# Normalised tiles of the second half in places of their own, and a last tile in two halves

### What is the reference?

```python
def _layernorm(x, axis=-1, eps=1e-5):
    m = jnp.mean(x, axis=axis, keepdims=True)
    v = jnp.var(x, axis=axis, keepdims=True)
    return (x - m) / jnp.sqrt(v + eps)

# x: 2048 x 1024 on each core
def attn(x, W_m, v_vec, W_proj, out_scale):       # x comes in normalised
    M = (rms_norm(x) @ W_m.T).reshape(B, T, 256, 2, 2)
    M = M / maximum(frobenius_norm(M), 1e-6)
    S = prefix_products_along_T(M)                # S[t] = M[t] @ ... @ M[0]
    h = (S @ v_vec).reshape(B, T, 512)
    return x + out_scale * (h @ W_proj.T)

def ffn(x, weight, aux_weight1, aux_weight2, bias):
    h = x @ weight @ aux_weight1 @ aux_weight2
    return jnp.tanh(h + bias)

x = x + attn(_layernorm(x), W_m, v_vec, W_proj, out_scale)
x = x + ffn(_layernorm(x), weight, aux_weight1, aux_weight2, bias)
```

### Which lines change?

The tiles of the second layer from n = 8 on are written to w12, each to a row block of its own, in place of the ring of three in xn; w12 has been read for the last time by the eighth f2 product, and the first such tile waits for that. Each of these tiles has its own semaphore for its transpose, and the wait of ScalarE for the transpose three tiles back is left for tiles 3 to 7 alone. For the last tile (n = 15) TensorE signals after the first 512 columns too, and tanh, the addition and the store each come as two instructions of 512 columns.

```diff
         s1_ready, cast_done, scan_done = sem("s1_ready"), sem("cast_done"), sem("scan_done")
         sq2_ready, r2_ready, xn2_ready = sem("sq2_ready"), sem("r2_ready"), sem("xn2_ready")
         v2_ready = sem("v2_ready")
-        tr = [sem(f"transposed{i}") for i in range(3)]
+        tr = [sem(f"transposed{i}") for i in range(11)]
         y_ready = sem("y_ready")
+        half_full, half_read = sem("half_full"), sem("half_read")
         y_out = [sem(f"y_out{q}") for q in range(NQ)]
         v_step, a_step, g_step = sem("v_step"), sem("a_step"), sem("g_step")
 
...
 
             return (xs[:, SLOT2[q]] if q < 2 else xthird if q == 2 else xlast)[:, jt, :]
 
-        def ring(n):
-
-            return n % 3
+        def xn2(n):
+
+            return xn[:, n % 3, :] if n < 8 else w12[:, n - 8, :]
+
+        def turned2(n):
+
+            return (tr[n % 3], 16 * (n // 3 + 1)) if n < 8 else (tr[n - 5], 16)
 
         def scaled(i):
 
...
                 e.wait_ge(xn2_ready, n + 1)
                 e.dma_start_transpose(
                     out=xnT[:, q % 2, :, 128 * jt:128 * (jt + 1)],
-                    in_=xn[:, ring(n), :]).then_inc(tr[ring(n)], 16)
+                    in_=xn2(n)).then_inc(turned2(n)[0], 16)
 
             def store(q, jt):
+                if q == 3 and jt == 3:
+                    for c in range(2):
+                        e.wait_ge(y_ready, 16 + c)
+                        sl = slice(512 * c, 512 * c + 512)
+                        e.dma_start(out=y_v[q, :, jt // 2, jt % 2, sl],
+                                    in_=xslot(q, jt)[:, sl]).then_inc(y_out[q], 16)
+                    return
                 e.wait_ge(y_ready, 4 * q + jt + 1)
                 e.dma_start(out=y_v[q, :, jt // 2, jt % 2, :],
                             in_=xslot(q, jt)).then_inc(y_out[q], 16)
...
             for jt in range(4):
                 store(3, jt)
             for q in range(NQ):
-                e.wait_ge(y_out[q], 64)
+                e.wait_ge(y_out[q], 80 if q == 3 else 64)
 
 
         def pool_program(e):
...
                 for c in range(2):
                     e.matmul(pair("f", q, jt)[:, 512 * c:512 * (c + 1)], ones[:, :],
                              bias3[:, 512 * c:512 * (c + 1)], start=True, stop=False)
-                e.wait_ge(tr[ring(n)], 16 * (n // 3 + 1))
+                e.wait_ge(*turned2(n))
                 for c in range(2):
                     for g in range(8):
                         mm = e.matmul(pair("f", q, jt)[:, 512 * c:512 * (c + 1)],
                                       xnT[:, q % 2, g, 128 * jt:128 * (jt + 1)],
                                       w123[:, g, 512 * c:512 * (c + 1)],
                                       start=False, stop=(g == 7))
+                    if n == 15 and c == 0:
+                        mm.then_inc(half_full, 1)
                 mm.then_inc(sem_full("f", q, jt), 1)
 
             e.wait_ge(id_in, 16)
...
                 n = 4 * q + jt
                 wait_read(e, "p", q, jt)
                 step(e.activation(nm[:, n:n + 1], xsum[:, n:n + 1], AF.Copy, scale=-1.0 / D))
-                if n >= 3:
-                    e.wait_ge(tr[ring(n)], 16 * (n // 3))
-                e.activation(xn[:, ring(n), :], xslot(q, jt), AF.Square,
+                if n == 8:
+                    wait_full(e, "f2", 7)
+                elif 3 <= n < 8:
+                    e.wait_ge(*turned2(n - 3))
+                e.activation(xn2(n), xslot(q, jt), AF.Square,
                              bias=nm[:, n:n + 1],
                              accum_out=ss[:, n:n + 1]).then_inc(sq2_ready, 1)
 
...
                 e.wait_ge(r2_ready, n + 1)
                 step(e.activation(nb[:, n:n + 1], nm[:, n:n + 1], AF.Copy,
                                   scale=r2[:, n:n + 1]))
-                e.activation(xn[:, ring(n), :], xslot(q, jt), AF.Identity,
+                e.activation(xn2(n), xslot(q, jt), AF.Identity,
                              bias=nb[:, n:n + 1],
                              scale=r2[:, n:n + 1]).then_inc(xn2_ready, 1)
 
             def tanh(q, jt):
                 n = 4 * q + jt
+                if n == 15:
+
+                    e.wait_ge(y_ready, n - NBT + 1)
+                    for c in range(2):
+                        if c:
+                            wait_full(e, "f", q, jt)
+                        else:
+                            e.wait_ge(half_full, 1)
+                        sl = slice(512 * c, 512 * c + 512)
+                        e.activation(bt[:, n % NBT, sl], pair("f", q, jt)[:, sl],
+                                     AF.Tanh).then_inc(half_read, 1)
+                    return
                 wait_full(e, "f", q, jt)
                 if n >= NBT:
                     e.wait_ge(y_ready, n - NBT + 1)
...
 
             def last_add(q, jt):
                 n = 4 * q + jt
+                if n == 15:
+                    for c in range(2):
+                        e.wait_ge(half_read, c + 1)
+                        sl = slice(512 * c, 512 * c + 512)
+                        e.scalar_tensor_tensor(xslot(q, jt)[:, sl], xslot(q, jt)[:, sl], br[:, n:n + 1],
+                                               bt[:, n % NBT, sl], OP.add, OP.add).then_inc(y_ready, 1)
+                    return
                 wait_read(e, "f", q, jt)
                 e.scalar_tensor_tensor(xslot(q, jt), xslot(q, jt), br[:, n:n + 1],
                                        bt[:, n % NBT, :], OP.add, OP.add).then_inc(y_ready, 1)
```

### Where does the old version spend its time?

One profiled execution on the slowest core, in us unless ns is written; L12 is line 12 of the kernel. 1 busy time (PEld: TensorE's weight loads), 2 busy tenths in 40 slices (PEclk: granted clock), 3 DMA queues, 4 the chain that ended last, 5 costly groups with the idle time before them and its releaser, 6 DMA issues.

```text
span 262.8 us, 3633 instructions; the slowest of 8 cores (259.2 to 262.8 us)
## 1 busy us (share of the span) xinstructions
PE 218.6 (83%) x1056; PEld 100.7 (38%) x1056; DVE 200.2 (76%) x330; ACT 173.7 (66%) x249; POOL 34.6 (13%) x61
## 2 busy tenths in 40 slices
PE   0033768599999399999999999999999999996891
PEld 0022233234444144454444444444444444442340
DVE  0389606888987899979999998898999889661131
ACT  2064359925569999999954888778567663379231
POOL 2082000200010000000000221143431110013000
PEclk9999999869999979999999999999999999999799
DMA  3969999999975219808938076423966753632623
GB/s 52 263 132 225 143 168 170 170 260 249 311 132 85 52 40 311 132 1 313 121 58 314 0 268 132 82 42 83 360 185 198 163 154 100 240 102 54 165 82 160
DMA packets 30490, 41.19 MB, mean 157 GB/s; under 512 B 22403, under 2 KB 22403, under 8 KB 30086
## 3 DMA queue, kind: packets, MB, share of 16 engines
q1 hardware_dynamic: 26000, 24.13, 32.8%
q0 software_dynamic: 4176, 16.78, 30.6%
q10 hardware_dynamic: 294, 0.05, 0.1%
HBM read 35.70 MB, written 8.39 MB: 168 GB/s over the span
## 4 chain that ended last, share of the span: by engine, by line
PE 70%; DMA 14%; ACT 8%; issue 3%; POOL 1%; DVE 1%; SPq 0%; ACTq 0%; DVEq 0%; POOLq 0%
PE ps L461 20%; PE ps L398 20%; PE ps L426 11%; DMA ws<-w_scan 9%; PE ps L441 9%; PE ps L412 7%; DMA xs<-x 4%; PE ps L456 2%; ACT xn L580 1%; PE ps L384 1%; ACT xn L578 1%; DMA xnT<-xn 1%; ACT xn L640 1%; POOL xs L317 1%; ACT bt L658 1%
## 5 line engine op out<-in xcount | busy, mean ns | idle before, releaser
L398 PE MATMUL ps<-xnT,ws 128*128 128x512 bf16 x256 | 61.8, 399 | 10.3 <-DMA ws<-w_scan 7.2
L461 PE MATMUL ps<-w,xnT 128*128 128x512 bf16 x256 | 59.5, 387 | 3.7 <-DMA xnT<-xn 3.7
L398 PEld LDWEIGHTS ps<-xnT,ws 128*128 128x128 bf16 x256 | 25.6, 102 | 43.1 <-issue 17.1
L461 PEld LDWEIGHTS ps<-w,xnT 128*128 128x128 bf16 x256 | 25.3, 99 | 35.6 <-issue 7.0
L384 PE MATMUL ps<-ident_sb,xn 128*128 128x128 bf16 x128 | 11.0, 241 | 24.3 <-ACT xn L568 22.2
L412 PE MATMUL ps<-w,w 128*128 128x512 bf16 x128 | 30.3, 394 | 0.3 <-ACT w L626 0.3
L441 PE MATMUL ps<-wpb,hT 128*128 128x512 bf16 x128 | 29.9, 379 | 0.0
L426 PE MATMUL ps<-w,w 128*128 128x512 bf16 x128 | 28.8, 379 | 0.0
L600 ACT ACTIVATE ab<-ps 128x1024 f32<-128x1024 f32 x16 | 16.4, 1023 | 17.6 <-PE ps L398 17.6
L658 ACT ACTIVATE bt<-ps 128x1024 f32<-128x1024 f32 x16 | 16.2, 1014 | 17.2 <-PE ps L461 17.2
L336 POOL TENSOR_SCALAR ve<-ss 128x1 f32<-128x1 f32 x16 | 6.9, 432 | 110.2 <-ACT xn L640 110.2
(11 more groups left out here) (86 smaller groups left out, 318.2 us busy)
## 6 DMA issues: line engine op xcount, KB each, us to landing
w<-w_ffn POOLq DMA_DIRECT2D x8, 512.0 KB, 9.6
xs<-x POOLq DMA_DIRECT2D x2, 2048.0 KB, 31.6
xs<-x SPq DMA_DIRECT2D x2, 2048.0 KB, 10.0
y<-xs SPq DMA_DIRECT2D x8, 512.0 KB, 3.5
xs<-x SPq DMA_DIRECT2D x4, 512.0 KB, 10.5
xs<-x POOLq DMA_DIRECT2D x4, 512.0 KB, 9.6
ws<-w_scan POOLq DMA_DIRECT2D x4, 512.0 KB, 20.0
w<-w_ffn1t POOLq DMA_DIRECT2D x2, 1024.0 KB, 32.6
```

The source lines that it names most:

```text
L398: mm = e.matmul(pair("m", q, h, ep)[:, 512 * e2:512 * (e2 + 1)], ws[:, job, e2, g, :], xnT[:, q % 2, g, :], start=(g == 0), stop=(g == 7))
L461: mm = e.matmul(pair("f", q, jt)[:, 512 * c:512 * (c + 1)], xnT[:, q % 2, g, 128 * jt:128 * (jt + 1)], w123[:, g, 512 * c:512 * (c + 1)], ...
```

### How fast was the old version?

| what | before |
|---|---|
| time, median of 3 runs | 265.08 us (263.94 to 265.66) |
| the profiled execution's own time | 264.31 us |
| its span on the slowest core | 262.8 us (all cores: 259.2 to 262.8) |
| TensorE busy (matmul) | 218.6 us, 83% |
| VectorE busy | 200.2 us, 76% |
| ScalarE busy | 173.7 us, 66% |
| GpSimd busy | 34.6 us, 13% |
| TensorE in the chain that ended last | 70% |

### What was predicted before the run?

The prediction took the uncovered tail after the last product (tanh, addition, store, 4.9 us) to set the end. Savings of 0.1 + 0.41 + 0.58 + 0.3 = 1.4 us turn 265.1 into 263.7 us, range 261.9 to 265.5.

### Did it help?

The edit saved 0.57% of the run time.

| what | before | after |
|---|---|---|
| time, median of 15 runs each | 264.17 us (263.63 to 266.13) | 263.01 us (262.18 to 264.60) |
| ratio to before, with its 95% interval | 1 | 0.9943 (0.9925 to 0.9961) |
| the profiled execution's own time | 264.31 us | 263.01 us |
| its span on the slowest core | 262.8 us | 261.5 us |
| spans of the other cores | 259.2 to 262.4 us | 254.9 to 260.8 us |

The kernel became faster by 0.57% (0.39% to 0.75%); the medians differ by 1.16 us.

What follows compares the result with a forecast made beforehand.

Steps and rivals of the forecast that it cites:

- the tail: After the last product: tanh, addition and store, 4.9 us, set the end; halves save 0.41, 0.58 and 0.3 us.
- the places of their own: Tiles 8 to 15: removes ScalarE's waits before squares, always already met; saves only the time to pass them, 0.1 us.
- Half a tanh: Last tile, ScalarE: first half runs under the last product; about 0.61 us stays exposed of 1.02, saving 0.41 us.
- half an addition: Last tile, after tanh: first half hidden under the product; about 0.7 us stays exposed of 1.28, saving 0.58 us.
- Half the store: End of kernel: only a half-size store stays exposed of 2.6 us; saving taken as 0.3 us, bounds 0 and 1.3.
- The feared way to a slower kernel: Last quarter, TensorE: two waits grow 1 us each, slow product twice; 3.7 us lost, 267.4 us; slower by over 1%: 0.06.

Runs made afterwards that it cites:

- the store whole: Against the whole change: the last tile goes out as one store of 512 KB after the second half's addition; 263.24 us, ratio 0.9973 to the kernel before.
- one half store: Against the whole change: the store of the last tile's first half left out, so 512 columns of the last 128 rows aren't written; one run, 262.96 us.

### Why was the prediction right, and which term was off?

The prediction said that the kernel would go from 265.1 to 263.7 us, by 1.4 us, nearly all of it in the tail, and that the places of their own would bring 0.1 us. Measured were 264.17 us before and 263.01 us after, 1.16 us less by the medians and 0.57% by the ratio (0.9943, 0.9925 to 0.9961, which is 1.0 to 2.0 us of 264.17).

**The main cause is the tail of the last tile, 1.01 us shorter.** After the last product nothing else is left to do, so tanh, addition and store of that tile are paid in full. In halves, the first half's tanh and addition run while TensorE computes the second half. On the slowest core the last addition then ended 1.53 us after the last product and not 2.54 us. With the halves alone, and the ring of three places as before, the kernel took 262.64 us against 263.98 us, ratio 0.9953 (0.9921 to 0.9985); with the places alone and the last tile whole 263.71 us, ratio 0.9998 (0.9968 to 1.0028).

**Half a tanh and half an addition: right, with one small term left out.** The prediction took the 0.19 us of a one-column instruction as what doesn't shrink, and so expected 0.61 us for half a tanh, saving 0.41. It took 0.60 us in place of 1.02 us: 0.42 saved. For half an addition it took 0.7 us; measured were 0.75 us in place of 1.28 us, 0.53 saved and not 0.58. The other 0.06 us of the 1.01 were not in the prediction: before, ScalarE passed a second wait between the product's end and the tanh, and the halves have that wait ahead of the product's end. The page "VectorE: DVE Perf Modes" of the Trainium skill, in its section on the trn2 errata, gives ScalarE from PSUM 172 cycles beside one per element at 1.2 GHz, which as an estimate is 0.57 us for 512 columns and 1.00 us for 1024; this trace (0.60 and 1.02) agrees to 0.03 us. For VectorE out of SBUF the same table has 58 cycles beside one per element at 0.96 GHz, as an estimate 0.59 and 1.13 us; here 0.75 and 1.28 us were measured, so the slope agrees (0.53 us for 512 columns more) and the fixed part doesn't.

**Half the store: the term that was off.** The prediction took 0.3 us off for a store of half the size, between bounds of 0 and 1.3. On the slowest core after the change the half landed in 2.6 us, as the whole one had before, and the time from the last addition to the span's end went from 3.05 to 3.03 us, so next to nothing was saved there. As medians over the eight cores this time was 3.06 us before, 3.00 us after, 2.82 us with the halves alone, and 2.77 us when the first half's store was left out. The 0.3 us is thus about right where the half landed in 2.4 us, which it did on most cores with or without the first half's store ahead of it (nine of sixteen, and seven of eight, counting 2.5 us on one core of each); on the others it landed in 2.6 to 3.7 us. Why stores land late on some cores no run here shows; whole stores did so too (3.8 and 3.9 us on two cores before). The section on the anatomy of one DMA in the page "DMA: Bandwidth & Descriptors" of the Trainium skill has, for DMAs that GpSimd issues, about 2.0 us as fixed and 436 bytes per ns for the rest: as an estimate 3.2 us for the whole and 2.6 us for the half. The stores here go out on SyncE's queue, and their traces show 2.6 and 2.4 us.

**The places: right, and small for the reason given.** The profile before had no wait of ScalarE for a transpose to free a place, so there was nothing to win but the passing of waits that were already met. Each took about 0.06 us (0.34 us from the start of one ScalarE instruction to the next with the wait, 0.28 us without it), and three of them lie ahead of the transpose of the quarter's second tile; with the places alone TensorE's wait for that tile fell from 2.33 to 2.19 us (means of eight cores), and in the whole change to 2.17 us. That is 0.14 to 0.17 us where the prediction had 0.1.

**The feared way to a slower kernel didn't come.** The prediction's worst case was that transposes out of the new places would land later and TensorE's clock would fall twice, 267.4 us. TensorE's two waits in the last quarter became no longer: 1.34 us before and 1.33 us after for the first (means of eight cores), 2.33 and 2.17 us for the second. The first product took 3.61 us on all eight cores before and after, and the second 5.30 us on eight cores before and on six after, so the clock fell no more often.

**The sum.** 1.01 us in the tail, about 0.16 us by the waits and 0.0 to 0.2 us by the store make 1.2 to 1.4 us. The medians say 1.16 us and the ratio's interval 1.0 to 2.0 us, which is too wide to tell a sum of 1.2 from one of 1.4. That the prediction's 1.4 us came so near is in part luck: 0.05 us too much for the addition stands against 0.06 us too little for the waits ahead of the squares and 0.06 us left out ahead of the tanh, and the 0.3 us for the store was not there on the slowest core. The run times alone leave room for all of that; the 1.01 us of the tail stands in the traces.

### What carries over to other kernels?

Look at what follows the last product: whatever no other work covers is paid in full, and cutting the last tile alone in two hides half of each step for the price of a second fixed part (2 x 0.60 - 1.02 = 0.18 us of tanh and 2 x 0.75 - 1.28 = 0.22 us of addition here, paid while TensorE was still at the second half). A wait that the profile never shows as waited for is worth only the time to pass it, 0.06 us each here, however good the reason to remove it sounds. When the last transfer is cut too, don't read its worth from one core: here a half store landed in 2.4 us on most cores and in 2.6 us, like a whole one, on the core that set the time.

### What did the runs show that was not expected?

TensorE's clock after equal waits. The second product of the last quarter follows a wait for its transpose. In six traces of eight cores each (before, after and the four experiments) the product took 5.30 us on 22 of the 48 cores and about 3.6 us on the other 26, 1.69 us less; the granted clock over the product was 0.68 on each of the 22, so part of it ran at 1.2 GHz, and 1.00 on each of the 26, all of it at 2.4 GHz. The waits ahead were 2.08 to 2.46 us on the first and 2.08 to 2.38 us on the others, and with halves alone two cores with a wait of 2.33 us each had 1.00 and 0.72 as the granted clock of the stretch 243 to 249 us. The counts by kernel were 8 of 8 before, 6 after, 1 with halves alone, 4 with places alone, 2 with the store whole and 1 with one half store, and the slowest core was among the 5.30 us ones in each of the six. Each count is of one execution. In these six traces all twelve cores with a mean granted clock of 0.981 or more over the span had the short product; none of the eight in the trace of the kernel before reached that, but 54 of the 232 cores in its 29 other runs did, as large a share as in the 15 runs of the kernel after (28 of 120). So 8 of 8 looks like a matter of that execution and not of the kernel before. What decides it no run here shows.

The mean granted clock of a span. It was higher after the change (0.9801 over all cores and runs, against 0.9783 in the 29 runs of the kernel before), which could pass for a cause of the gain. But TensorE is idle after its last product, and the clock fell in that time: from the last product's end to the span's end it was 0.94 on the slowest core before and 1.00 on the slowest core after. Over the eight cores of one trace each, this idle end takes 0.0023 off the mean before and 0.0007 after, by an estimate from the clock and the length of these stretches, nearly all of the difference. A shorter tail raises the mean clock; here it is a result and not a cause.
